# Image buffer with the row chunk outermost: a group is four blocks of 512 bytes

**Profiler page.** The page is one execution under the profiler, slowest core; times in us unless marked ns, Lnnn a source line. Parts: engine busy times, 40 slices in busy tenths (PEclk is TensorE's granted clock), DMA queues, the critical chain, the costliest instruction groups (busy, mean ns, idle before and its releaser), DMA issues. The chain is left out here.

```text
span 4050.7 us, 100464 instructions
## 1 busy us (share of the span) xinstructions
PE 3728.0 (92%) x43494; PEld 2640.3 (65%) x43494; DVE 2477.3 (61%) x3895; ACT 1726.2 (43%) x2706; POOL 0.2 (0%) x4
## 2 busy tenths in 40 slices
PE   2699989899898998989898998989989899899989
PEld 1384469745795458944598446974579545894459
DVE  4763587446773487733976358744677348771296
ACT  2550257313672137611575025731367213761156
POOL 0000000000000000000000000000000000000000
PEclk9899999999999999999999999999999999999999
DMA  8976448765587546864388644876558754783334
GB/s 221 284 194 237 178 140 259 244 224 183 155 262 241 197 157 210 266 236 180 129 256 250 239 178 145 258 246 220 186 156 259 244 190 164 209 264 124 135 118 156
DMA packets 522997, 829.81 MB, mean 205 GB/s; under 512 B 31888, under 2 KB 330896, under 8 KB 498960
## 3 DMA queue, kind: packets, MB, share of 16 engines
q1 hardware_dynamic: 519952, 822.82, 62.2%
q10 hardware_dynamic: 2560, 0.08, 0.0%
HBM read 537.58 MB, written 285.21 MB: 203 GB/s over the span
## 5 line engine op out<-in xcount | busy, mean ns | idle before, releaser
L752 PE MATMUL banks<-image,arena 128*128 128x512 f16 x6144 | 1345.3, 382 | 46.0 <-issue 39.0
L752 PEld LDWEIGHTS banks<-image,arena 128*128 128x128 f16 x6144 | 604.6, 99 | 784.9 <-issue 72.7
L886 DVE COPY image<-banks 128x512 f32<-128x512 f32 x128 | 88.5, 692 | 927.1 <-PE banks L752 927.1
L814 PE MATMUL banks<-taps_hi,arena 128*128 128x96 f16 (+2 forms) x9216 | 603.8, 204 | 49.8 <-DVE stage L1007 26.1
L849 ACT ACTIVATE image<-banks 128x512 f32<-128x512 f32 x128 | 76.5, 598 | 1256.2 <-PE banks L752 1256.2
L569 PE MATMUL banks<-dct_scaled,transposed 128*128 128x128 f32 x4096 | 551.2, 279 | 30.5 <-DVE image L608 30.3
L814 PEld LDWEIGHTS banks<-taps_hi,arena 128*128 128x128 f16 x9216 | 533.8, 100 | 57.1 <-issue 49.8
L814 PE MATMUL banks<-taps_lo,arena 128*128 128x96 f16 (+2 forms) x4608 | 551.8, 204 | 0.0
L569 PEld LDWEIGHTS banks<-dct_scaled,transposed 128*128 128x128 f32 x4096 | 506.8, 195 | 32.3 <-issue 32.3
L989 DVE TENSOR_TENSOR arena<-image,arena 128x512 f16<-128x512 f32 x512 | 353.6, 693 | 284.4 <-ACT image L869 284.0
L779 PE MATMUL banks<-transposed,idct_scaled 128*128 128x512 f32 x1024 | 522.2, 594 | 0.0
(11 more groups left out here) (105 smaller groups left out, 4309.9 us busy)
## 6 DMA issues: line engine op xcount, KB each, us to landing
image<-in_x SPq DMA_DIRECT2D x256, 512.0 KB, 6.8
arena<-a_split SPq DMA_DIRECT2D x256, 512.0 KB, 4.2
x_transposed<-transposed SPq DMA_DIRECT2D x512, 256.0 KB, 4.5
out<-stage SPq DMA_DIRECT2D x240, 512.0 KB, 4.5
arena<-x_transposed SPq DMA_DIRECT2D x72, 1024.0 KB, 4.8
stage<-in_x SPq DMA_DIRECT2D x28, 2048.0 KB, 8.2
transposed<-in_x SPq DMA_DIRECT2D x28, 2048.0 KB, 7.8
stage<-x_transposed SPq DMA_DIRECT2D x56, 1024.0 KB, 4.8
```

The lines of the kernel that those rows point to most:

```text
L752: last = nc.tensor.matmul(bank, a_ring[:, k % 2, c, w_part, o * P:(o + 1) * P], Z16[:, :, c, x_part, k, :], start=(c == 0 and w_part == 0 ...
L814: nc.tensor.matmul(banks[r][:, at * C:(at + hi - lo) * C], h_ring[:, g % HSLOTS, s, u, at_row:at_row + P], t_part[:, r, lo * C:hi * C], st ...
```

**Starting point.**

| | us |
|---|---|
| median of three runs | 4051.19 |
| profiled execution, its own time | 4052.53 |
| span of its trace | 4050.7 |
| PE (TensorE matmuls) busy | 3728.0 (92%) |
| DVE (VectorE) busy | 2477.3 (61%) |
| ACT (ScalarE) busy | 1726.2 (43%) |
| DMA, mean | 205 GB/s, 829.81 MB, 522997 packets |
| packets under 512 B / 2 KB / 8 KB | 31888 / 330896 / 498960 |
| granted TensorE clock, mean | 0.966 of full speed |

**Computes.**

```python
def _L0_conv_ref(x, weight):                       # weight: (512, 512, 16)
    Ahat = jnp.einsum('Ddc,kc->Ddk', weight, M)    # M: 16-point DCT
    Xhat = jnp.einsum('Ndnc,kc->Ndnk', x, M)
    Chat = jnp.einsum('Ddk,Ndnk->NDnk', Ahat, Xhat)
    return jnp.einsum('NDnk,kc->NDnc', Chat, M)

def _L1_conv_ref(x, filters, bias):                # 3 x 3, 16 -> 16 channels
    return jax.lax.conv_general_dilated(x, filters, (1, 1), 'SAME',
        dimension_numbers=('NHWC', 'HWIO', 'NHWC')) + bias

x = x + _L0_conv_ref(_gn(x), L0_conv_weight)
x = x + _L1_conv_ref(_gn(x), L1_conv_filters, L1_conv_bias)
```

**Patch.** The buffer's order changes from group, chunk, 128 values to chunk, group, 128 values. A load of 8 groups is still four transfers of 512 KB, but each now writes 4 KB without a gap in each partition, where it wrote eight pieces of 512 bytes at a pitch of 2 KB. What used a group as one run of 512 values now uses four runs of 128 at a pitch of 32 KB: the normalisation and split of the convolution stage, the addition of the residual, and the statistics. A row of the products (one channel of one chunk, 64 groups of 8 values) has a pitch of 512 bytes in place of 2 KB.

```diff
--- before.py
+++ after.py
@@ -123,11 +123,12 @@
         t_rows = t_dram.rearrange("(r q) m u g i -> q r m u (g i)", r=2)
 
 
-        Z = sb("image", [P, NG, BANK])
-        Zx = Z[:, :, :].rearrange("p g (c w) -> p g c w", c=CHUNKS)
-        Z16 = Z[:, :, :].bitcast(FP16).rearrange("p g (c s k n) -> p g c s k n", c=CHUNKS, k=C, s=2)
-
-        Zm = Z[:, :, :].rearrange("p g (h u r k n) -> p g h u r k n", h=HALVES, u=2, r=2, k=C)
+        Z = sb("image", [P, CHUNKS, NG, P])
+        Zx = Z[:, :, :, :].rearrange("p c g w -> p g c w")
+        Z16 = Z[:, :, :, :].bitcast(FP16).rearrange("p c g (s k n) -> p g c s k n", k=C, s=2)
+
+        Zm = Z[:, :, :, :].rearrange("p (h u) g (r k n) -> p g h u r k n", h=HALVES, r=2, k=C)
+        Zh = Z[:, :, :, :].rearrange("p (u h) g i -> p g u h i", u=2)
         arena = sb("arena", [P, HSLOTS * 2 * 2 * (PAIRS + 2)], FP16)
         a_ring = arena[:, 0:2 * CHUNKS * 2 * H].rearrange("p (r c s o) -> p r c s o", r=2, c=CHUNKS, s=2)
         h_ring = arena[:, :].rearrange("p (r s u h) -> p r s u h", r=HSLOTS, s=2, u=2)
@@ -248,9 +249,9 @@
 
         def x_stats_of(dve, t, i, groups=range(GROUPS)):
             dve.wait_ge(x_in[i], X_LOADED)
-            v = Z[:, 8 * i:8 * i + 8, :].rearrange("p g w -> p (g w)").rearrange("p (n c) -> p n c", c=C)
+            v = Z[:, :, 8 * i:8 * i + 8, :].rearrange("p c g (n k) -> p c (g n) k", k=C)
             for q in groups:
-                t.done(nc.vector.bn_stats(xstat[:, q, i, :], v[:, :, GC * q:GC * q + GC]))
+                t.done(nc.vector.bn_stats(xstat[:, q, i, :], v[:, :, :, GC * q:GC * q + GC]))
 
 
 
@@ -325,7 +326,7 @@
                 h, r = divmod(c, 2)
                 rows = src[:, 2 * P * h:2 * P * (h + 1), 2 * BW * i:2 * BW * (i + 1), :]
                 part = rows.rearrange("b (p r) w k -> r p (b w k)", r=2)[r]
-                eng.dma_start(Zx[:, 8 * i:8 * (i + 1), c, :], part.rearrange("p (g n) -> p g n", g=8))\
+                eng.dma_start(Z[:, c, 8 * i:8 * (i + 1), :].rearrange("p g n -> p (g n)"), part)\
                    .then_inc(arrived[i], 16)
 
         X_LOADED = 16 * CHUNKS
@@ -365,8 +366,8 @@
                 for i in range(NG // 8):
                     dve.wait_ge(w_in[i], X_LOADED)
                     t.done(nc.vector.tensor_reduce(w_max[:, i:i + 1],
-                                                   Z[:, 8 * i:8 * i + 8, :].rearrange("p g w -> p (g w)"),
-                                                   AX.X, ALU.max, apply_absolute_value=True))
+                                                   Z[:, :, 8 * i:8 * i + 8, :].rearrange("p c g w -> p c (g w)"),
+                                                   AX.XY, ALU.max, apply_absolute_value=True))
                 dve.wait_ge(t.sem, t.n)
                 t.done(nc.vector.reduce_max(own_largest, w_max, AX.X))
                 assert t.n == W_LARGEST
@@ -534,6 +535,12 @@
 
         def f_part(g, s):
             return Z16[:, g, :, s, :, :].rearrange("p c k n -> p c (k n)")
+
+        def image_of(g):
+            return Zh[:, g, :, :, :]
+
+        def split_of(g, s):
+            return h_ring[:, g % HSLOTS, s, :, 1:PAIRS + 1].rearrange("p u (h i) -> p u h i", h=HALVES)
 
         def f_centred(g):
             return f_rows(g).rearrange("p r (h i) -> p r h i", h=HALVES)
@@ -863,10 +870,9 @@
                         for g in range(done, split_goal(n)):
                             if g >= HSLOTS:
                                 act.wait_ge(c_product, HALVES * ((g - HSLOTS + 1) // RG + 1))
-                            nc.scalar.activation(h_ring[:, g % HSLOTS, 0, :, 1:PAIRS + 1],
-                                                 Z[:, g, :].rearrange("p (u i) -> p u i", u=2), ACT.Identity,
+                            nc.scalar.activation(split_of(g, 0), image_of(g), ACT.Identity,
                                                  bias=h_shift, scale=h_scale)
-                            nc.scalar.activation(Z[:, g, :], Z[:, g, :], ACT.Identity,
+                            nc.scalar.activation(image_of(g), image_of(g), ACT.Identity,
                                                  bias=h_shift, scale=h_scale).then_inc(c_norm, 1)
                         done = split_goal(n)
                         if following is not None:
@@ -894,15 +900,15 @@
 
                     def stats(g):
                         dve.wait_ge(b_sum, g + 1)
-                        t.done(nc.vector.bn_stats(ystat[:, g, :], Z[:, g, :]))
+                        t.done(nc.vector.bn_stats(ystat[:, g, :], Z[:, :, g, :]))
 
                     for g in range(NG):
                         j, i = divmod(g, GB)
                         dve.wait_ge(b_product, g + 1)
                         dve.wait_ge(restage_in[j % QUADS], RESTAGED * (j // QUADS + 1))
-                        nc.vector.tensor_tensor(Z[:, g, :].rearrange("p (u i) -> p u i", u=2),
-                                                ps[:, AHEAD + g % 4, :].rearrange("p (u i) -> p u i", u=2),
-                                                residual_of(j, i), ALU.add)\
+                        nc.vector.tensor_tensor(image_of(g), ps[:, AHEAD + g % 4, :]
+                                                .rearrange("p (u h i) -> p u h i", u=2, h=HALVES),
+                                                residual_of(j, i).rearrange("p u (h i) -> p u h i", h=HALVES), ALU.add)\
                           .then_inc(b_sum, 1)
                         if g >= 1:
                             stats(g - 1)
@@ -986,9 +992,7 @@
                             n = HALVES * j + h
                             for g in range(done, split_goal(n)):
                                 dve.wait_ge(c_norm, g + 1)
-                                nc.vector.tensor_tensor(h_ring[:, g % HSLOTS, 1, :, 1:PAIRS + 1],
-                                                        Z[:, g, :].rearrange("p (u i) -> p u i", u=2),
-                                                        h_ring[:, g % HSLOTS, 0, :, 1:PAIRS + 1], ALU.subtract)\
+                                nc.vector.tensor_tensor(split_of(g, 1), image_of(g), split_of(g, 0), ALU.subtract)\
                                   .then_inc(c_lo, 1)
                             done = split_goal(n)
                             if following is not None:
```

**Forecast.** The prediction took TensorE to bound most of the span, and transfers the weight load and weight transform, each run once. Its sum was 4051 - 17 - 20 - 4 = 4010 us, range 3993 to 4034 us.

**Effect.** Run time stayed within half a per cent, up by 0.16%.

The changed kernel took 4060.43 us (median of 16 runs, 4054.78 to 4065.32) beside 4052.05 us (16 runs, 4047.51 to 4056.64) for the kernel before: ratio 1.0016, 95% interval 1.0009 to 1.0023. In a second comparison it took 4054.49 us (10 runs) beside 4058.01 us (19 runs): 0.999, interval 0.9979 to 1.0001. The two differ in sign and both lie within 0.25%; neither shows the gain of 1% that was forecast. The profiled execution took 4055.55 us, with a span of 4053.7 us.

A forecast was written before the change was run, and what follows sets the result against it.

The forecast's parts named there:

- The weight load saves 17 us: Weight load, run once: 16.8 MB at an assumed 400 GB/s need 42 us in place of 59, 17 us less.
- The weight transform saves 20 us, down to VectorE's floor of 90 us with a start and a tail: Weight transform, about 75 to 193 us: loads take 17 us less of the queues; VectorE's 90 us is next floor; 20 us counted.
- Loads beside the convolution give 4 us back, since PE hardly waits there: Next image's loads beside the convolution: less queue time, but PE hardly waits there; 4 us saved for all seven.
- Access patterns with a 32 KB pitch cost nothing: VectorE and ScalarE access patterns: one more level and a 32 KB pitch, counted as nothing.
- The way to a slower kernel that had been named, VectorE's operations growing longer: Inverse transform: 1,024 VectorE additions and statistics each 60 ns longer, 61 us more, ending at 4075 us; slower had chance 0.06.

**Why the prediction was wrong.**

The forecast was 4010 us, 1% faster; the changed kernel measured 1.0016 and 0.999 of the kernel before. The main cause: loading in 4 KB pieces won 24 us before the first product and lost 28 us in the seven convolution stages that have the next image's loads beside them, for the larger part because TensorE ran out of instructions there. Its 16 KB instruction packets started late behind the loads, and its stalls of this kind rose from 17 (14.1 us) to 39 (32.2 us). With the four transfers of each such load spread over four steps, and still in 4 KB pieces, stalls fell to 8 (5.4 us) and the kernel took 0.991 of the time before; with 512-byte pieces in those loads alone, and the rest as changed, it took 0.992.

- **The weight load saves 17 us.** Right. The last weights landed at 47.8 us in place of 64.1, 16.3 us earlier, at 376 to 407 GB/s where 400 had been assumed and 284 measured before.
- **The weight transform saves 20 us, down to VectorE's floor of 90 us with a start and a tail.** Too much: it got 7.9 us shorter (133.3 to 125.4 us; 10.4 us in a second profile). The forecast left TensorE out. The matmuls of the transform ran from 75.1 to 179.8 us before, and PE was busy for 92.9 of these 104.7 us; after the change it was busy for 90.2 of 99.5 us. So this stretch had some 12 us to give, and gave about 5; the rest of the 7.9 us is in the steps between it and the forward transform. The queues' rate rose only from 301 to 331 GB/s, and VectorE still waited 23.1 us for loads (28.2 before). In the kernel half of the traffic is stores in 2 KB pieces that the change doesn't touch, and the loads of 8 groups go out only when 8 groups of the weights have been transposed; how much of the remaining wait comes from that was not tested.
- **Loads beside the convolution give 4 us back, since PE hardly waits there.** This is the step that failed: the seven stages lost 27.7 us in place of giving 4, which took back all that the head had won. "PE hardly waits" was read as "the transfers have no hold on PE". But PE does depend on one transfer that no semaphore tells of, its own instructions, and small stalls of that kind stood in the profile before already (14.1 us over seven stages, the two of the first stage right after loads were issued). Less busy DMA engines (0.72 in place of 0.81) did not help. Before the change none of the 237 instruction packets of these stages started with 60 or fewer instructions left for TensorE to run before it needed the packet; after it 8 did.
- **Access patterns with a 32 KB pitch cost nothing.** Right. The statistics stayed at 683 ns, the inverse transform at 94.5 us, and with every load in eight transfers of 512-byte pieces the new order ran at 0.9982 and the old one at 0.9981 of the kernel before. The way to a slower kernel that had been named, VectorE's operations growing longer, did not happen.

Of the 27.7 us that the seven stages lost in the profile, the idle time of these stalls accounts for 18.1. A stall costs somewhat more than its idle time, which begins only when the last matmul has ended, 0.2 to 0.3 us after its start, while matmuls here start 0.02 to 0.04 us apart. Counted from start to start, less the usual distance, the stalls cost 39.2 us in place of 18.0, so 21.2 of the 27.7 us. TensorE stood at its lower clock (1.2 GHz in place of 2.4) for 138.0 us of these stages in place of 127.3, which can cost at most half of the difference, 5.3 us. That leaves some 1 us. In a second profile of the changed kernel the seven stages lost 29.2 us: 16.2 by stalls counted so, and with 151.8 us at the lower clock up to 12 by that. What brought the lower clock stays open.

What is behind the late start of the packet is narrowed but not settled. Spreading the four transfers of a load over four steps removes most of it with pieces of 4 KB, so it matters how many are issued at once. With each load in eight transfers, 2 KB pieces cost 11 us more than 512-byte ones, so their size or the faster pace of their issue matters too; no run separates the two. A data packet of 4 KB, which is one piece, occupies a DMA engine for 202 ns in these stages, one of 512 bytes for 29 to 31 ns.

The Trainium skill, "DMA: Bandwidth & Descriptors", section "Queues, rings and completion order", says that each DMA engine takes turns between its queues a whole packet at a time, about 9 to 17 descriptors. A packet in that sense is a bundle of pieces, more than the single piece that the profile calls a packet. By that rule, as an estimate with one descriptor to a piece, a turn of the data queue would be some eight times as many bytes with 4 KB pieces as with 512-byte ones, and an instruction packet could have to wait for such a turn. The 11 us between 2 KB and 512-byte pieces fit that, and no run here shows the turns themselves.

Two things stay open: why making every load in eight transfers of half the size, still in 512-byte pieces, was worth 0.2% in either buffer order without a trace in the profile, and why the same changed kernel came out at 1.0016 once and at 0.999 once. The kernel before had medians of 4052.05, 4061.15 and 4058.01 us in the three comparisons, so such medians can differ by up to 9 us.

**What to carry to other kernels.**

Larger pieces make a stage faster where the queues are its limit; beside a stage of many short matmuls (here 256 TensorE instructions in about 6.5 us) they can cost more than they give, here because instruction packets started late behind bursts of loads. Where stalls called "issue" lie 256 instructions apart, spread the transfers over the stage, or make the pieces small there alone: here that turned no gain into one of 0.9% and 0.8%. A PE that never waits for data is not proof that transfers can't slow it. And before a saving in the queues is counted in full, look at every engine's busy time in that stretch: in the weight transform TensorE was busy for 92.9 of 104.7 us, which had not been counted.

**What the runs showed of the hardware.**

- TensorE's instruction stream can be the limit: every stall by issue in the convolution stages ended 1.20 to 1.64 us after a 16 KB instruction packet had landed, in every kernel run here. Within a stage they stood multiples of 256 traced instructions apart, or one less than that.
- With almost nothing beside them (0.08 MB of filter taps), the weight loads ran at 284 GB/s in 512-byte pieces, and at 376 to 407 GB/s in 4 KB pieces.
- The issue of a 512 KB transfer took 1.16 us on average in 1,024 pieces beside the convolution, and 0.46 us in 128 pieces. That the slower issue of small pieces acts as a brake on what stands in the queues is possible and was not tested by itself.
- VectorE and ScalarE took the same time for four runs of 128 values 32 KB apart as for one run of 512: 683 ns for the statistics, 694 against 693 ns for the difference, 802 ns for the normalisation.
